# Dummy products of zeros on TensorE in the opening of an adaLN transformer block

## The diff under test

TensorE issues products of a zero block with a zero block into the fourth scores bank at five places: 12 behind a wait for the zeroed `mod_acc`, ahead of everything else; 1 ahead of the wait for the modulation rows; 2 and 1 around the third norm transpose; 4 ahead of the first round. Nothing reads their result, and the first scores overwrite it. Nothing else is changed.

```diff
--- before.py
+++ after.py
@@ -539,6 +539,14 @@
                     ins = nc.tensor.transpose(out[:, j * P:(j + 1) * P], probs[:, uu % HG, j * P:(j + 1) * P], t["ident"][:])
                 ins.then_inc(s["turned"], 1)
 
+            def keep_running(n):
+
+
+                for _ in range(n):
+                    nc.tensor.matmul(s_bank[3][:], t["mod_acc"][:, 0:P], t["mod_acc"][:], start=True, stop=True)
+
+            pe.wait_ge(s["mod_added"], 1)
+            keep_running(12)
             pe.wait_ge(s["ident_loaded"], 16)
             pe.wait_ge(s["rows_loaded"], 16 * 4)
             pe.wait_ge(s["scale_rows_loaded"], 16 * 4)
@@ -553,6 +561,7 @@
             ins.then_inc(s["mod_psum"], 1)
             norm_transposes(0, 0)
             norm_transposes(0, 1)
+            keep_running(1)
             pe.wait_ge(s["mod_rows"], 2)
             for n in range(2):
                 for kb in range(KB):
@@ -561,12 +570,15 @@
                                               mod_w[rs, 0, kb * P:(kb + 1) * P], t["ident"][rs, rs])
                 ins.then_inc(s["modc_psum"], 1)
 
+            keep_running(2)
             norm_transposes(0, 2)
+            keep_running(1)
             norm_transposes(0, 3)
             for kb in range(KB):
                 project("q", 0, 3 * kb, 3 * kb + 3)
                 project("k", 0, 3 * kb, 3 * kb + 3)
             project("q", 1, 0, 3 * KB)
+            keep_running(4)
 
             for m in range(M):
                 b, g = divmod(m, G)
```

## What the kernel has to compute

```python
mod = (_silu(L0_c) @ L0_wmod).reshape(4, 6, 1, -1)        # c: 4x512, wmod: 512x3072
sa, ca, ga, sb, cb, gb = (mod[:, i] for i in range(6))
ga, gb = (sign(g) * max(abs(g), 0.25) for g in (ga, gb))
h = layernorm(x) * (1 + ca) + sa
x = x + ga * attention(h)      # 16 heads of 32; rotary q, k; softmax, masked after it; Wo, bo
h = layernorm(x) * (1 + cb) + sb
x = x + gb * ffn(h)            # Hadamard, up and gate 512->2048, silu(gate)*up, Hadamard, down
```

## Where the time went without the edit

| | |
|---|---|
| median of 3 runs | 1016.87 us (1015.86 to 1017.76) |
| the profiled execution, its own time | 1016.97 us |
| its span in the trace, mean granted clock | 1015.2 us, 0.991 |
| TensorE busy over the span | 963.7 us (95%) |
| VectorE / ScalarE / GpSimd busy | 681.1 / 431.3 / 341.0 us |
| first pass of the q projection starts | 20.04 us |
| v projection of block 0 starts | 39.67 us, after 0.74 us of waiting for the v weights' lower part |

### One profiled run, no edit

One profiled execution on the slowest core, in us unless ns is written; L12 is line 12 of the kernel. 1 busy time (PEld: TensorE's weight loads), 2 busy tenths in 40 slices (PEclk: granted clock), 3 DMA queues, 4 the chain that ended last, 5 costly groups with the idle time before them and its releaser, 6 DMA issues.

```text
span 1015.2 us, 15038 instructions
## 1 busy us (share of the span) xinstructions
PE 963.7 (95%) x5337; PEld 723.1 (71%) x5337; DVE 681.1 (67%) x1117; ACT 431.3 (42%) x1028; POOL 341.0 (34%) x446
## 2 busy tenths in 40 slices
PE   5899999999999999877999999999999999999998
PEld 2666666656666666653888888888888888888886
DVE  5778787798787887897445545455555454554788
ACT  3488888888888887346211111111111101111100
POOL 1579588587697767654200000000000000000000
PEclk9999999999999999999999999999999999999999
DMA  8302400601203501510530210211202103000242
GB/s 286 125 1 95 136 12 18 197 37 59 89 12 95 192 27 63 194 56 0 125 52 10 42 21 1 42 21 30 34 0 42 21 1 50 13 1 1 83 136 92
DMA packets 110538, 63.84 MB, mean 63 GB/s; under 512 B 89256, under 2 KB 92140, under 8 KB 108928
## 3 DMA queue, kind: packets, MB, share of 16 engines
q1 hardware_dynamic: 108176, 59.18, 20.8%
q10 hardware_dynamic: 2160, 3.67, 1.1%
q0 software_dynamic: 128, 0.03, 0.0%
HBM read 47.11 MB, written 15.75 MB: 62 GB/s over the span
## 4 chain that ended last, share of the span: by engine, by line
PE 51%; DVE 1%; issue 0%; DVEq 0%
PE bank L1706 34%; PE bank L1724 16%; PE bank L1186 1%; DVE gab L1822 1%; DVE arena L1826 0%; DVE act_f L1778 0%; DVE pair_x_hi L1784 0%; DVEq L1825 0%; DVE pair_x_lo L1786 0%; DVEq L1766 0%; DVEq L1776 0%
## 5 line engine op out<-in xcount | busy, mean ns | idle before, releaser
L1753 ACT ACTIVATE act_f<-bank,ffn_scale 128x512 f32<-128x512 f32 x64 | 44.1, 689 | 395.7 <-PE bank L1706 395.7
L951 DVE TENSOR_REDUCE neg_max<-bank 128x1 f32<-128x512 f32 x256 | 158.8, 682 | 53.2 <-PE bank L515 53.0
L697 ACT ACTIVATE probs<-bank,neg_max 128x512 f32<-128x512 f32 x256 | 175.0, 699 | 13.7 <-DVE neg_max L951 13.0
L1778 DVE SCALAR_TENSOR_TENSOR act_f<-bank,ffn_scale,act_f 128x512 f32<-128x512 f32 x64 | 48.0, 750 | 178.2 <-PE bank L1706 178.1
L678 ACT ACTIVATE probs_t<-bank 128x128 f32<-128x128 f32 (+3 forms) x256 | 106.4, 446 | 45.5 <-PE bank L539 45.4
L539 PEld LDWEIGHTS bank<-ident,probs 128*128 128x128 f32 x640 | 74.1, 140 | 68.9 <-issue 54.0
L539 PE MATMUL bank<-ident,probs 128*128 128x128 f32 x640 | 105.9, 280 | 4.0 <-ACT ht_f L648 2.4
L1109 POOL TENSOR_SCALAR_AFFINE_SELECT probs_t<-probs_t 128x128 f32<-128x128 f32 x256 | 83.1, 335 | 77.9 <-ACT probs_t L678 76.5
L1797 DVE TENSOR_TENSOR arena<-bank,arena 128x512 f32<-128x512 f32 x112 | 77.3, 690 | 40.5 <-PE bank L1724 37.4
L1706 PE MATMUL bank<-h_hi,wug_hi 128*128 128x512 f32 x256 | 99.7, 389 | 1.8 <-DVEq L1766 1.8
L1706 PE MATMUL bank<-h_lo,wug_hi 128*128 128x512 f32 x256 | 99.6, 389 | 0.0
(11 more groups left out here) (233 smaller groups left out, 1779.2 us busy)
## 6 DMA issues: line engine op xcount, KB each, us to landing
tile_a<-in_L_attn_x SPq DMA_DIRECT2D x4, 1024.0 KB, 6.7
wdn<-in_L_ffn_W_down SPq DMA_DIRECT2D x4, 1024.0 KB, 5.1
tile_b<-in_L_wmod SPq DMA_DIRECT2D x4, 1024.0 KB, 6.2
wd_d<-wdn SPq DMA_DIRECT2D x4, 1024.0 KB, 9.2
raw_ug<-in_L_ffn_W_up SPq DMA_DIRECT2D x28, 128.0 KB, 3.1
raw_ug<-in_L_ffn_W_gate SPq DMA_DIRECT2D x28, 128.0 KB, 3.1
raw_dn<-wd_d SPq DMA_DIRECT2D x56, 64.0 KB, 2.2
attn_d<-attn_out SPq DMA_DIRECT2D x12, 256.0 KB, 2.0
```

The lines of the kernel that those rows point to most:

```text
L697: nc.scalar.activation(probs[:, u % HG, :], s_bank[u % HG][:], ACT.Exp, bias=neg_max[:, m % 2, u:u + 1], accum_out=row_sum[:, m % 2, u:u + ...
L951: nc.vector.tensor_reduce(neg_max[:, m % 2, u:u + 1], s_bank[h][:], AX.X, ALU.max, negate=True).then_inc(s["neg_max_done"], 1)
L1753: nc.scalar.activation(act_f[:, ib % 2, :], g_bank[ib % 2][:], ACT.Silu, scale=fs[:, 1, e * EB + ib:e * EB + ib + 1]).then_inc(s["silu_don ...
L1778: nc.vector.scalar_tensor_tensor(out=f, in0=u_bank[ib % 2][:], scalar=fs[:, 0, e * EB + ib:e * EB + ib + 1], in1=f, op0=ALU.mult, op1=ALU. ...
```

## On the chip

Change in run time: +0.33%.

The kernel with the dummies takes 1019.30 us (median of 10 runs, 1018.21 to 1021.94), the kernel before 1016.52 us in the 10 runs beside it. The ratio is 1.0033, 95% interval 1.0023 to 1.0043: slower, by 2.8 us between the medians.

The account below looks back on a forecast made before the run. Bound by a serial start, its shift reaching the end: 4.9 us late at the transpose, 2.8 after modulation, 4.1 at q and k, 2.1 after warm passes; sum 2.1 us later, 1019.0 us, range 1016.6 to 1020.8.

Parts of the forecast that it names:

- small transpose: Start of the kernel: could run at 9.09 us, but twelve dummies end near 14.0 us, so it is 4.9 us late.
- behind the modulation product: After the modulation product in the opening: warm, it takes 3.4 us instead of 5.59, leaving net 2.8 us late.
- first q pass: Start of q and k: single dummy before the transposes adds 0.6 us, those around norm transposes 0.7, so 4.1 us late.
- after the q and k passes: End of first k and q: warm passes return 2.0 us, so these, the rotation and the v split are 2.1 us late.
- v projection and second scores: End of the opening: v projection waits for its weights, little of the last dummies' delay counts, sum 2.1 us later.
- whole kernel: At the kernel's end: the opening's shift arrives undiminished behind a nearly full TensorE, 2.1 us later.
- Price of a dummy: Each full-width f32 product of 512 columns on TensorE: 0.86 us at speed, twice that while cold.
- modulation product right behind the dummies: In the opening, behind the first twelve dummies: it runs warm, 3.4 us instead of 5.59.
- Ten q and k passes at half clock: First q and k projections: ten passes about 0.43 us apart instead of 0.23; run warm, that returns 2.0 us.
- the four would matter little: Ahead of first scores: four dummies (3.4 us) fill a 2.10 us hole, scores about 3.4 us late, little of it counts.
- slow records at the start: First group of dummies from 1.64 us: about 4 us cold for the first five records, the other 19 at 0.43 us.

## Review

### Why the prediction was right, and where it was off

**The main cause.** The twelve dummies at the front run for 12.6 us, from 1.70 to about 14.2 us, while the bias rows land at 9.09 us. TensorE works its list in order, so the small transpose that everything else waits for starts at 14.16 us, 5.07 us late; the prediction put this step at 4.9 us. With twelve cut to six and all else kept, the second block of scores (44.67 us with the whole change, 42.84 before) starts 4.34 us earlier, and the time goes from 1.0033 of the kernel before to 0.9990, which is 4.4 us. A kernel without any dummy in which ScalarE delays the same product by 3.8 us has its second scores 3.16 us late and takes 3.7 us longer. So it is the place of the dummies ahead of the transpose that costs, and the shift reaches the end.

**The sum, step by step.** Each figure is how late the work is against the kernel before.

| | forecast | measured |
|---|---|---|
| small transpose | 4.9 | 5.07 |
| behind the modulation product | 2.8 | 2.97 |
| first q pass | 4.1 | 3.90 |
| after the q and k passes | 2.1 | 2.28 |
| v projection and second scores | 2.1 | 1.83 |
| whole kernel | 2.1 | 2.8 (medians) |

The prediction's own step from 4.9 to 2.8 takes off 5.59 - 3.4 = 2.19 and so should have given 2.7, which changes nothing. The mechanism was right at each step up to the v projection. That 1019.0 us was forecast and 1019.30 measured is closer than the working deserves: the forecast started from 1016.87 us, and the kernel before took 1016.52 in the runs beside the change; the opening shifted by a little less than forecast, and some 1 us more was lost far behind it, for which the sum had no term.

**Price of a dummy.** The forecast took 0.86 us for one at full clock and twice that at the start, from the scores. The group of four ahead of the scores starts at 32.72 us and lets them start at 36.24, which is 0.88 us each. This is a true f32 product; a single pass of the same width starts 0.23 us after the one before it. The Trainium skill, page "FP8 and Floating Point Precision", section "TensorE Precision Notes", says that true FP32 makes four passes through the array; four times 0.23 is 0.92, near the 0.88 of the trace.

**What a busy engine gains.** The modulation product right behind the dummies was forecast at 3.4 us and took 3.63 (5.59 before). Ten q and k passes at half clock were forecast to give 2.0 us back. In the trace before only eight of them stand 0.43 us apart, and 1.6 us came back: the first q pass was 3.90 us late (23.94 against 20.04), the start of the next projection 2.28 us (29.82 against 27.54). Here the granted clock was 0.57 in the mean from 20 to 24 us before and 1.00 after. The Trainium skill, page "TensorE: Matmul & The Clock Gate", section "What's actually happening", says that "the default state is throttled, and activity releases the throttle"; the trace agrees in what follows a pause, with one reservation: in the very first stretch its clock rows read 1.00 while the modulation product's records took 976 ns instead of about 600, so there the records and not the clock column tell the speed.

**An effect on GpSimd that the forecast had no term for.** From 2.28 us late to 1.83: these 0.45 us come from the split of the v weights, which takes 6.45 us when the four dummies ahead of the scores are there and 6.90 before. In the traces without the four, the last of its four pieces starts while VectorE multiplies with the sine table and takes 1.73 us; with the four, the scores and that VectorE product come later and the piece takes 1.27. This holds in all seven traces, three with the four dummies and four without. The forecast said that the four would matter little although they put the scores about 3.4 us late (measured: 36.24 against 32.69 us). It was right that the delay of the scores is not on the path (with the scores 1.8 us earlier nothing is gained), and missed what the four give: without them the second scores come 0.9 us later, about half of it by this split, the rest by passes at half clock behind a pause of 2.12 us ahead of the scores.

**Filling a pause is worth something only where the next work is on the path.** The later eight dummies, without the twelve, start the second scores 1.40 us earlier than in the kernel before: about 1.0 us is gained by the start of the next projection (26.56 against 27.54 us), where the q and k passes run at full clock, and 0.45 us by the split. The twelve alone, without the eight, start them 2.67 us late.

**The term that was missing.** The opening explains 1.83 of the 2.8 us between the medians. In all seven traces the attention from the second to the 62nd block of scores takes 339.9 to 340.1 us, and the part from the first product of the feed-forward to the end 533.1 us. Only the stretch between them, where the attention part ends and the feed-forward input is prepared, varies: 99.2 us in the kernel before, 100.0 with the whole change, 99.2 with six instead of twelve, 100.2 without the twelve, 101.8 with the twelve alone, 98.5 without the last four, 100.7 with the delay on ScalarE. There pauses of TensorE are frequent, and the granted clock falls in some of them, in the profiled execution before in three places (from about 413, 451 and 468 us), after in four, one of them twice as long (from about 392, 415, 450 and 477 us):

```profile
390.00:396.00 6.00, 5.16 (x23) 3.06 (x24) 3.91 (x7) 4.28 (x14) 3.69 (x6) 0.72 0.00 0
414.00:424.00 10.00, 7.73 (x28) 6.28 (x29) 7.20 (x21) 0.88 (x2) 4.82 (x4) 0.66 0.68 231
```

One execution each is little to go by: the kernel before alone spreads over 1013.98 to 1020.10 us in 31 runs. Put against their shift of the second scores, the ratios are higher by 1.5 us (whole change, and six instead of twelve), 2.7 us (without the twelve), 1.7 us (twelve alone), 2.4 us (without the last four), and 0.6 us (delay without dummies), each with an interval of 1 to 1.7 us to either side, and the shift itself is from one trace, where the same opening differs by up to 0.55 us between executions.

The mean granted clock of every run says a little more. An estimate of the time that an execution spends at half clock is twice the span times what the clock lacks to 1: 18 and 19 us on average in the 17 and 31 runs of the kernel before on two chips (mean 0.9912 and 0.9905), 15 us in the 10 runs of the changed one (0.9927). By the traces some 7 us of the former lie in the opening, and none of the latter. Behind the opening that leaves 11 to 12 us before and 15 after, 2 to 4 us more with the change; at passes 0.43 us apart instead of 0.23 they cost at most about half of that, 1 to 2 us. The same estimate for the part behind the opening gives 15 us with six, 16 without the twelve and 16 with the twelve alone, so more time at half clock far behind the opening fits the excess of these four. It does not fit the kernel without the last four (10 us, and an excess of 2.4 us). What sets this part stays open; no run here took the middle of the kernel apart.

### What to carry to other kernels

Work that is put in to keep an engine busy has to end before the real work can start: count it in the engine's own time (0.88 us for an f32 product of 512 columns at full clock) and against the landing time of the first input (9.09 us here), and leave a margin: the first records of such a group stood 0.86 us apart instead of 0.43, for 3 to 6 us from the first, and how long differed from run to run. A pause is worth filling if the work right behind it is bound by TensorE and on the path; a group far ahead of it is forgotten by the time the passes come (twelve dummies until 14 us, passes at half clock from 23 us). Delaying work that is not on the path can still move the path, when it changes what two other engines do at the same time. And here a shift of the first 45 us passed to the end in full, since the attention behind it left nothing to make up for it, but executions of one kernel differ by more than that, so it takes many runs to see it in the time.

### What the runs showed that was not expected

- The same twelve dummies ended at different times in three executions: the transpose behind them started at 14.16 us (whole change), 13.89 us (twelve alone) and 13.61 us (without the last four). Six of them held it until 9.81 us, 0.7 us behind the rows, where 9.1 us was expected. The difference lies in the slow records at the start. They begin at 1.70 us in all four and are slow until about 4.8 us (without the last four), 5.3 us (twelve alone), 5.9 us (whole change) and 7.5 us (six). The forecast took about 4 us for it.
- TensorE busy until 19.0 us, with one pause of 0.27 us, did not keep the clock: four microseconds of short transposes with pauses of 0.28, 1.41 and 0.56 us between them, and it was at its lower level from about 22.4 to 25.8 us.
- A shift of the opening by -2.5 to +3.2 us leaves the 340 us of attention rounds behind it unchanged to within 0.3 us, in seven traces.
